# Combine weights of a mixture of experts: turned by VectorE and spread by DMA, instead of turned and spread by TensorE

## The chip, the cores and the metric

One core of a Trainium2 chip runs the whole program. The metric is device time in microseconds (us), the median of the runs shown. TensorE (PE, with its weight loads as PEld), VectorE (DVE), ScalarE (ACT) and GpSimd (POOL) compute; SyncE (SP) issues nearly all DMAs. The engines run their own instruction streams and meet at semaphores.

## The reference

The input x is 2 x 256 x 16 x 16, so 512 tokens of 256 channels. Two blocks are added to it; the change is in the first, a mixture of 8 experts behind a group norm:

```python
logits = x @ gate_w.T
probs = softmax(logits); rw, sel = top_k(probs, 2); rw = rw / sum(rw)
combine = sum(one_hot(sel, 8) * rw[..., None], axis=1)      # 512 tokens x 8 experts
for e in range(8):
    h = gelu(x @ w1[e].T) * (x @ w3[e].T)
    out = out + combine[:, e:e+1] * (h @ w2[e].T)
```

The second block is an attention over channels with a top-9 mask.

## The kernel before

Channels and hidden units lie on the partitions and tokens along the free dimension. Each fp32 product is made of three matmul passes over high and low parts (`w_hi`, `w_lo`, `xn_hi`, `xn_lo`, `h_hi`, `h_lo`). An expert has two halves f = 0, 1 of 128 hidden units; (e, f) names one half below. For a half:

- PE makes two products of 6 matmuls each, for gelu (bank `a_ps`) and for the factor beside it (`b_ps`), L666. This is `ab(e, s, f)`.
- ACT applies gelu (L481) and DVE multiplies by the other product: `ungated`, L1043, `multiply`.
- DVE multiplies by the combine weights of the expert, which must lie along the tokens and be the same on all 128 partitions (`gates`): `h`, L1052, `apply_gate`.
- ACT rounds it to `h_hi` (L437, `h_high`), and DVE subtracts to get `h_lo` (L941, `h_low`).
- PE multiplies by w2, 6 matmuls, L746 (`y`).
- For the next expert ACT rounds the weights to `w_hi` (L437; `ab_hi` 128x512, `y_hi` 128x256) and POOL subtracts to get `w_lo` (L289; `ab_lo`, `y_lo`).

The order on each engine is written out by hand. PE is one expert ahead: `ab` of (2,0) comes before `y` of (0,0). The routing (top 2 of the logits) runs on DVE while PE makes the products of experts 0 and 1, and ends with `combine`, 128 tokens on the partitions x 4 x 8. To become `gates` it goes two ways:

- Experts 0 and 1: PE turns `combine` by 4 transposes (`turn_combine`, L674), DVE splits the result into two parts (L1094, L941), PE spreads them over 128 partitions by two matmuls with a selector (`first_gates`, L732), and ACT and DVE copy one bank each (`gates_out`).
- Experts 2 to 7: ACT copies the turned rows (`rows_copy`), SP writes them to DRAM (L262), waits for the landing, and reads them back spread over the partitions by three DMAs (L267), behind the weight load of expert 3 (`load(3, 1)`, L258).

Of the kernel before, what the change touches and what calls it, by code (L numbers as in the profile page):

```python
# [28 lines left out]
P = 128  # L29
# [7 lines left out]
BLOCK = 32  # L37
EPS = 1e-5
# [11 lines left out]
SEL_LO = 32  # L50
# [4 lines left out]
def build_program(nc, x, w_moe, w_gate, w_attn, bias, out, gate_rows):  # L55
# [3 lines left out]
    with ExitStack() as ctx:  # L59
        def sb(name, shape, dt=F32):  # L60
            return ctx.enter_context(nc.sbuf_tensor(name, shape, dt))

        def sem(name):
            return ctx.enter_context(nc.semaphore(name))
# [11 lines left out]
        selector = sb("selector", [P, E])  # L76
        neg_ident = sb("neg_ident", [P, P], F32R)
        still = sb("still", [P, T], mybir.dt.bfloat16)
        selector_r = sb("selector_r", [P, E], F32R)
# [35 lines left out]
        combine = sb("combine", [P, TT, E])  # L115
        combine_t = sb("combine_t", [P, T], F32R)
        combine_rows = sb("combine_rows", [E, T])
# [46 lines left out]
        gate_bank = [bank[4], bank[6]]  # L164
# [12 lines left out]
        mean_mat_made, ident_made, selector_made = sem("mean_mat_made"), sem("ident_made"), sem("selector_made")  # L177
# [15 lines left out]
        zeroed, turned_ps = sem("zeroed"), sem("turned_ps")  # L193
        combine_hi_ready, combine_lo_ready = sem("combine_hi_ready"), sem("combine_lo_ready")
        selector_ready, gates_ps = sem("selector_ready"), sem("gates_ps")
        gates_ready = [sem(f"gates_ready{k}") for k in range(2)]
# [40 lines left out]

        def loads_of(e, s):

            return 16 if e < 3 else 8 * (e + s)  # L240

        @block.sync
        def _(sp):
            for q in range(B * CT):
                b, t = q // CT, q % CT
                sp.dma_start(x_sb[:, t, b, :], x_v[:, t, b, :]).then_inc(x_in[q], 16)  # L246
            sp.dma_start(w_raw[:, 0, 0:WAB], w_moe[0:P, 0:WAB]).then_inc(w_first, 16)
            sp.dma_start(gate_sb[:], w_gate).then_inc(gate_in, 16)
            sp.dma_start(w_raw[:, 0, WAB:WE], w_moe[0:P, WAB:WE]).then_inc(w_in[0], 16)
            sp.dma_start(w_raw[:, 1, :], w_moe[P:2 * P, :]).then_inc(w_in[1], 16)  # L250
            sp.dma_start(w_raw[:, 2, :], w_moe[2 * P:3 * P, :]).then_inc(w_in[2], 16)
            sp.dma_start(bias_sb[:], bias).then_inc(bias_in, 16)

            def load(e, s):
                spent = FT if e == 4 else FT * (e - 1)
                sp.wait_ge(wy_hi, spent)
                sp.wait_ge(wy_lo, spent)
                sp.dma_start(w_raw[:, s, :], w_moe[bass.ds(e * P, P), :]).then_inc(w_in[s], 16)  # L258

            load(3, 1)  # L260
            sp.wait_ge(rows_ready, 1)
            sp.dma_start(gate_rows, combine_rows[:]).then_inc(rows_out, 16)  # L262
            sp.wait_ge(rows_out, 16)
            for k in range(1, E // 2):
                pair = slice(2 * k, 2 * k + 2)
                spread = gate_rows[pair, :].rearrange("(o e) t -> o e t", o=1).to_broadcast([P, 2, T])
                sp.dma_start(gates[:, 2 * k * T:2 * (k + 1) * T].rearrange("p (e t) -> p e t", e=2),  # L267
                             spread).then_inc(gates_in[k], 16)
# [12 lines left out]
        def _(pool):  # L281
# [48 lines left out]
            table(selector[:], 0.0, (selector[:], 1.0, ALU.not_equal, 0, [[-1, E]], 1),  # L330
                  (selector[:], 1.0, ALU.not_equal, -SEL_LO, [[-1, E]], 1)).then_inc(selector_made, 1)
            for e in range(E):
                nc.gpsimd.memset(expert_no[:, :, e:e + 1], float(e)).then_inc(expert_no_made, 1)
            nc.gpsimd.memset(combine_t[:].bitcast(F32), 0.0).then_inc(zeroed, 1)
# [101 lines left out]
        def _(act):  # L436
# [52 lines left out]
            def gates_out(e):  # L489
                act.wait_ge(gates_ps, e + 1)  # L490
                copy(gates[:, e * T:(e + 1) * T], gate_bank[0][:]).then_inc(gates_ready[0], 1)

            def rows_copy():
                act.wait_ge(combine_lo_ready, 1)
                copy(combine_rows[:], turn_bank[0:E, :]).then_inc(rows_ready, 1)

            act.wait_ge(selector_made, 1)
            copy(selector_r[:], selector[:]).then_inc(selector_ready, 1)
# [25 lines left out]
            rows_copy()  # L524
            gates_out(0)
            h_high(0, 0, 0, reused=False)
            h_high(0, 0, 1, reused=False)
            gelu_a(1, 1)
# [102 lines left out]
        def _(pe):  # L631
# [27 lines left out]
            def ab_part(e, s, f, m, cols=WHOLE, before_last=None):  # L659
                ps, done = ((a_ps[f], a_done), (b_ps[f], b_done))[m]  # L660
                for k, t, w, xx in passes_of(e, s, f, m, cols):
                    if t == 0 and k == 2 and before_last:
                        before_last()
# [5 lines left out]
            def turn_combine():  # L669

                pe.wait_ge(ident_made, 1)
                pe.wait_ge(combine_ready, 1)
                for tt in range(TT):
                    last = nc.tensor.transpose(turn_bank[0:E, tt * P:(tt + 1) * P], combine[:, tt, :], ident[:])  # L674
                last.then_inc(turned_ps, 1)
# [51 lines left out]
            def first_gates():  # L727

                for part in (selector_ready, zeroed, combine_hi_ready, combine_lo_ready):
                    pe.wait_ge(part, 1)  # L730
                for k in range(2):
                    mm(gate_bank[k][:], selector_r[:, k:k + 1].to_broadcast([P, P]), combine_t[:],  # L732
                       start=True, stop=True).then_inc(gates_ps, 1)

# [26 lines left out]
            ab_part(1, 1, 0, 1, before_last=turn_combine)  # L761
# [164 lines left out]
        def _(dve):  # L926
# [118 lines left out]
            def apply_gate(e, s, f, cols=WHOLE, later=0, reused=True):  # L1045

                u = FT * e + f + later
                dve.wait_ge(ungated_ready, u + 1)
                if reused:
                    dve.wait_ge(h_hi_ready, u - 1)  # L1050
                    dve.wait_ge(h_lo_ready, u - 1 - later)
                tt_op(h[:, f, cols], ungated[:, s, f, cols], gates[:, bass.ds(e * T + cols.start, cols.stop - cols.start)],  # L1052
                      ALU.mult).then_inc(h_ready, 1)
# [50 lines left out]
            multiply(1, 1, 1, reused=False)  # L1104
            dve.wait_ge(gates_ready[1], 1)
# [59 lines left out]
            def mark_ninth(b):  # L1165

                r = CT * b
                for t in range(CT):
                    dve.wait_ge(eight_marked[t], b + 1)
                dve.wait_ge(zeroed, 2)  # L1170
# [116 lines left out]
```

## Time and profile before

| | |
|---|---|
| median of 3 runs | 103.71 us (103.55 to 103.78) |
| the profiled execution: its own time, its span | 103.75 us, 102.0 us |
| mean granted TensorE clock | 0.998 |
| busy in the span: PE, DVE, ACT, POOL | 95%, 74%, 52%, 56% |

The span runs from the first to the last instruction; 1.75 us of the execution's own time lie around it. All times of rows are counted from the start of the span. Instructions of one shape are not all shown with one length (a 128x512 `h` on DVE takes 0.68 to 1.68 us): a length can hold a wait inside the instruction, behind its semaphores.

### The profile page before, as it was taken

To read this page: it belongs to the slowest core of one execution; us is meant where nothing else is said; L and a number is where in the kernel's file an instruction comes from. 1 tells how busy PE (TensorE), PEld (TensorE's weight loads), DVE (VectorE), ACT (ScalarE), POOL (GpSimd) and SP (SyncE) were. 2 spreads that over 40 slices of the span, in tenths; PEclk is the share of its full clock that TensorE was granted. 3 is DMA by queue.
4 is the path that set the end of the run, shared out by engine and by line. 5 is a ranking of instruction groups with operands and counts; after the bars stand their busy time and mean duration, and the time that the engine had idled before them with its cause. 6 is when DMAs were issued, how large, how long until landed. Compare 5 with 4: busy or idle time off the path is not lost.

```text
span 102.0 us, 1749 instructions
## 1 busy us (share of the span) xinstructions
PE 96.6 (95%) x545; PEld 82.0 (80%) x545; DVE 76.0 (74%) x184; ACT 53.0 (52%) x114; POOL 56.9 (56%) x81
## 2 busy tenths in 40 slices
PE   5996999999999999999999999999999999999890
PEld 3666988778888888888888889899999788899770
DVE  1699477599766967966957662787797999998971
ACT  5149831546474373472562567635432955878430
POOL 6414795970283844834835739999722225468110
PEclk9999999999999999999999999999999999999999
DMA  2899300072996006305990000000000000000033
GB/s 62 241 306 400 126 0 0 3 217 106 265 383 275 0 3 161 157 0 188 421 403 16 0 0 0 0 0 6 0 0 0 3 0 6 0 0 0 0 103 103
DMA packets 3336, 10.09 MB, mean 99 GB/s; under 512 B 632, under 2 KB 1656, under 8 KB 3200
## 3 DMA queue, kind: packets, MB, share of 16 engines
q1 hardware_dynamic: 3040, 9.73, 27.5%
q10 hardware_dynamic: 288, 0.26, 0.8%
q8 instruction: 4, 0.07, 0.3%
q14 instruction: 4, 0.03, 0.1%
HBM read 9.45 MB, written 0.54 MB: 98 GB/s over the span
## 4 chain that ended last, share of the span: by engine, by line
PE 84%; DMA 4%; DVE 2%; SPq 2%; POOL 2%; issue 1%; ACT 1%; DVEq 0%; POOLq 0%
PE bank L666 41%; PE bank L746 22%; PE bank L834 6%; DMA w_raw<-w_moe 4%; PE bank L852 3%; PE bank L692 3%; PE bank L845 2%; PE bank L876 2%; PE bank L722 2%; SPq L246 2%; PE bank L898 1%; POOL v_lo L289 1%; PE bank L815 1%; ACT w_hi L437 1%; DVE expo L1213 0%
## 5 line engine op out<-in xcount | busy, mean ns | idle before, releaser
L289 POOL TENSOR_TENSOR w_lo<-w_raw,w_hi 128x256 fp32r<-128x256 f32 (+1 forms) x31 | 33.4, 1090 | 22.3 <-ACT w_hi L437 18.6
L437 ACT ACTIVATE h_hi<-h 128x512 fp32r<-128x512 f32 (+1 forms) x18 | 10.5, 585 | 27.6 <-DVE h L1052 27.6
L666 PE MATMUL bank<-xn_hi,w_hi 128*128 128x512 f32 (+1 forms) x68 | 19.7, 370 | 0.0
L666 PE MATMUL bank<-xn_lo,w_hi 128*128 128x512 f32 (+1 forms) x68 | 19.6, 370 | 0.0
L666 PE MATMUL bank<-xn_hi,w_lo 128*128 128x512 f32 (+1 forms) x68 | 19.5, 368 | 0.0
L1052 DVE TENSOR_TENSOR h<-ungated,gates 128x512 f32<-128x512 f32 (+1 forms) x18 | 18.9, 1057 | 0.4
L941 DVE TENSOR_TENSOR h_lo<-h,h_hi 128x512 fp32r<-128x512 f32 (+1 forms) x16 | 11.1, 698 | 9.3 <-ACT h_hi L437 9.2
L437 ACT ACTIVATE w_hi<-w_raw 128x512 fp32r<-128x512 f32 (+1 forms) x32 | 15.7, 512 | 0.3 <-PE bank L746 0.2
L1043 DVE TENSOR_TENSOR ungated<-gelu,bank 128x512 f32<-128x512 f32 (+1 forms) x18 | 11.3, 625 | 5.4 <-ACT gelu L481 4.1
L666 PEld LDWEIGHTS bank<-xn_hi,w_lo 128*128 128x128 f32 x68 | 12.2, 188 | 2.4
L666 PEld LDWEIGHTS bank<-xn_lo,w_hi 128*128 128x128 f32 x68 | 12.1, 188 | 2.3
L666 PEld LDWEIGHTS bank<-xn_hi,w_hi 128*128 128x128 f32 x68 | 12.1, 188 | 2.1
L481 ACT ACTIVATE gelu<-bank 128x512 f32<-128x512 f32 (+1 forms) x18 | 9.5, 535 | 4.7 <-DVE ungated L1043 2.2
L746 PE MATMUL bank<-h_hi,w_hi 128*128 128x256 f32 (+1 forms) x44 | 11.2, 336 | 0.0
L746 PE MATMUL bank<-h_lo,w_hi 128*128 128x256 f32 (+1 forms) x44 | 11.2, 335 | 0.0
L746 PE MATMUL bank<-h_hi,w_lo 128*128 128x256 f32 (+1 forms) x44 | 11.0, 331 | 0.0
L746 PEld LDWEIGHTS bank<-h_hi,w_hi 128*128 128x128 f32 x44 | 7.6, 189 | 1.1
L746 PEld LDWEIGHTS bank<-h_hi,w_lo 128*128 128x128 f32 x44 | 7.5, 189 | 0.9
L746 PEld LDWEIGHTS bank<-h_lo,w_hi 128*128 128x128 f32 x44 | 7.4, 189 | 0.9
L286 POOL TENSOR_TENSOR rstd<-variance,minus_half 128x2 f32<-128x2 f32 x4 | 2.9, 737 | 8.1 <-DVE variance L990 5.8
L637 PE MATMUL bank<-still 128*128 128x256 bf16 x34 | 6.2, 368 | 1.2 <-DVE still L1011 1.2
L289 POOL TENSOR_TENSOR wl_lo<-wl_raw,wl_hi 128x512 fp32r<-128x512 f32 x4 | 6.9, 1744 | 0.0
(154 smaller groups left out, 148.4 us busy)
## 6 DMA issues: line engine op xcount, KB each, us to landing
w_raw<-w_moe SPq DMA_DIRECT2D x7, 768.0 KB, 5.8
gates<-gate_rows SPq DMA_DIRECT2D x3, 512.0 KB, 5.1
wl_raw<-w_attn SPq DMA_DIRECT2D x1, 1024.0 KB, 8.0
x_sb<-x SPq DMA_DIRECT2D x4, 128.0 KB, 2.5
w_raw<-w_moe SPq DMA_DIRECT2D x1, 512.0 KB, 4.8
w_raw<-w_moe SPq DMA_DIRECT2D x1, 256.0 KB, 4.4
out<-expo SPq DMA_DIRECT2D x2, 128.0 KB, 1.7
out<-expo ACTq DMA_DIRECT2D x2, 128.0 KB, 1.7
```

The costliest lines, as they stand in the source:

```text
L289: nc.gpsimd.tensor_tensor(out_, whole, hi.bitcast(F32), ALU.subtract).then_inc(s, 1)
L437: copy = lambda out_, in_, **k: nc.scalar.activation(out_, in_, ACT.Copy, **k)
L481: nc.scalar.activation(gelu[:, f, cols], a_ps[f][:, cols], ACT.Gelu).then_inc(gelu_ready, 1)
L637: mm(into[:, 0:N], still[:, 0:P], still[:, 0:N], start=True, stop=True)
L666: last = mm(ps[:, cols], w, xx, start=(k == 0 and t == 0), stop=(k == 2 and t == CT - 1))
L692: return mm((a_ps, b_ps)[m][0][:, image(b)], w[:, 0, col:col + P], xx[:, t, b, :], start=(k == 0 and b == 0 and t == 0), stop=(k == 2 and ...
L746: done = mm(into(t), w[:, s, c:c + P], hh[:, s, f, cols], start=(t in first and k == 0), stop=(last and k == 2), skip_group_check=True)
L834: last = mm(qk_bank[b][n][:], xx[:, t, b, n * P:(n + 1) * P], w[:, c:c + 2 * C], start=(k == 0 and t == 0), stop=(k == 2 and t == CT - 1))
L852: return mm(s_bank[b][dt][:, 0:C], q[:, b, n, dt * P:(dt + 1) * P], kk[:, b, n, C:2 * C], **flags)
L941: tt_op(out_, whole, hi.bitcast(F32), ALU.subtract).then_inc(s, 1)
L1043: tt_op(ungated[:, s, f, cols], gelu[:, f, cols], b_ps[f][:, cols], ALU.mult).then_inc(ungated_ready, 1)
L1052: tt_op(h[:, f, cols], ungated[:, s, f, cols], gates[:, bass.ds(e * T + cols.start, cols.stop - cols.start)], ALU.mult).then_inc(h_ready, 1)
```

## The change

The turned weights no longer come from PE. `combine` is laid out as expert x tile of tokens along the free dimension, 32 columns, and one DVE transpose of 32x32 blocks turns it; partition 32k + 4e + t then holds 32 tokens of tile t and expert e. SP writes this to DRAM as (k, e, tile and token), 128 runs of 128 bytes. It then reads all experts' weights back: those of experts 0 and 1 by a DMA each (runs of 512 bytes, four for a partition), those of the pairs behind them by a DMA each (runs of 1 KB), with the load of expert 3 between the two. `apply_gate` reads `gates` through a view with runs of 32 elements.

```diff
-            load(3, 1)
             sp.wait_ge(rows_ready, 1)
-            sp.dma_start(gate_rows, combine_rows[:]).then_inc(rows_out, 16)
+            sp.dma_start(gate_rows.rearrange("k e q -> (k e q)").rearrange("(p i) -> p i", i=BLOCK),
+                         combine_rows[:]).then_inc(rows_out, 16)
             sp.wait_ge(rows_out, 16)
+            for e in range(2):
+                sp.dma_start(gates_of(0)[:, :, e, :], pair_of_rows(0)[:, :, e, :].to_broadcast([P, QT, P])
+                             ).then_inc(first_gates_in[e], 16)
+            load(3, 1)
             for k in range(1, E // 2):
...
-            rows_copy()
-            gates_out(0)
+            gelu_a(1, 1)
             h_high(0, 0, 0, reused=False)
             h_high(0, 0, 1, reused=False)
-            gelu_a(1, 1)
...
-            ab_part(1, 1, 0, 1, before_last=turn_combine)
+            ab_part(1, 1, 0, 1)
...
-            first_gates()
             ab_part(1, 1, 1, 1)
             ab(2, 0, 0)
-            for half in gates_ready:
-                pe.wait_ge(half, 1)
...
+                gate = gates_of(e // 2)[:, :, e % 2, :].rearrange("p k (t i) -> p t k i", i=BLOCK)
+                tt_op(by_quarter(h[:, f, cols]), by_quarter(ungated[:, s, f, cols]),
+                      gate[:, cols.start // P:cols.stop // P, :, :], ALU.mult).then_inc(h_ready, 1)
...
-            tt_op(combine[:], part1[:], part2[:], ALU.add).then_inc(combine_ready, 1)
+            tt_op(combine[:].rearrange("p e t -> p t e"), part1[:], part2[:], ALU.add).then_inc(combine_ready, 1)
+            dve.wait_ge(combine_ready, 1)
+            nc.vector.transpose(combine_rows[:], combine[:].rearrange("p e t -> p (e t)")).then_inc(rows_ready, 1)
             multiply(0, 0, 1, reused=False)
-            dve.wait_ge(turned_ps, 1)
-            dve.wait_ge(zeroed, 1)
-            nc.vector.tensor_copy(combine_t[0:E, :], turn_bank[0:E, :]).then_inc(combine_hi_ready, 1)
-            dve.wait_ge(combine_hi_ready, 1)
-            low(combine_t[SEL_LO:SEL_LO + E, :], turn_bank[0:E, :], combine_t[0:E, :], combine_lo_ready)
-            multiply(1, 1, 0, reused=False)
-            gates_out(1)
-            dve.wait_ge(gates_ready[0], 1)
+            for f in range(FT):
+                multiply(1, 1, f, reused=False)
+            dve.wait_ge(first_gates_in[0], 16)
             apply_gate(0, 0, 0, reused=False)
             apply_gate(0, 0, 1, reused=False)
             h_low(0, 0, 0, reused=False)
             h_low(0, 0, 1, reused=False)
-            multiply(1, 1, 1, reused=False)
-            dve.wait_ge(gates_ready[1], 1)
+            dve.wait_ge(first_gates_in[1], 16)
             apply_gate(1, 1, 0)
```

The selector tables, their setup on POOL and ACT, and a memset of `combine_t` on POOL go as well.

VectorE, from the first instruction behind `combine` to the last of expert 1, before (`ungated` is `multiply`, `h` is `apply_gate`):

```order
L1043 TENSOR_TENSOR ungated<-gelu,bank 128x512
L1094 CAST combine_t<-bank 8x512
L941 TENSOR_TENSOR combine_t<-bank,combine_t 8x512
L1043 TENSOR_TENSOR ungated<-gelu,bank 128x512
L1063 COPY gates<-bank 128x512
L1052 TENSOR_TENSOR h<-ungated,gates 128x512 x2
L941 TENSOR_TENSOR h_lo<-h,h_hi 128x512 x2
L1043 TENSOR_TENSOR ungated<-gelu,bank 128x512
L1052 TENSOR_TENSOR h<-ungated,gates 128x512
L941 TENSOR_TENSOR h_lo<-h,h_hi 128x512
L1052 TENSOR_TENSOR h<-ungated,gates 128x512
L941 TENSOR_TENSOR h_lo<-h,h_hi 128x512
```

The same place with the change (L1059 is the transpose, L1010 `multiply`, L1023 `apply_gate`, L908 `h_low`):

```order
L1059 STREAM_TRANSPOSE combine_rows<-combine 128x32
L1010 TENSOR_TENSOR ungated<-gelu,bank 128x512 x3
L1023 TENSOR_TENSOR h<-ungated,gates 128x512 x2
L908 TENSOR_TENSOR h_lo<-h,h_hi 128x512 x2
L1023 TENSOR_TENSOR h<-ungated,gates 128x512
L908 TENSOR_TENSOR h_lo<-h,h_hi 128x512
L1023 TENSOR_TENSOR h<-ungated,gates 128x512
L908 TENSOR_TENSOR h_lo<-h,h_hi 128x512
```

The multiplication of (1,1) now stands ahead of the first gate instead of behind the `h_lo` of expert 0.

SyncE's DMAs from the last load of the start on, before:

```order
L252 DMA bias_sb<-bias 128x2
L258 DMA w_raw<-w_moe 128x1536
L262 DMA gate_rows<-combine_rows 8x512
L267 DMA gates<-gate_rows 128x1024 x3
L258 DMA w_raw<-w_moe 128x1536 x3
```

And with the change:

```order
L250 DMA bias_sb<-bias 128x2
L262 DMA gate_rows<-combine_rows 128x32
L266 DMA gates<-gate_rows 128x4x128 x2
L256 DMA w_raw<-w_moe 128x1536
L271 DMA gates<-gate_rows 128x4x256 x3
L256 DMA w_raw<-w_moe 128x1536 x3
```

The write of the rows moves ahead of the load of expert 3, and two reads come in behind it.

## Rows read from the trace of the kernel before

**Rows 1.** The page's DMA rate in 40 equal slices of 2.55 us

```profile
GB/s 62 241 306 400 126 0 0 3 217 106 265 383 275 0 3 161 157 0 188 421 403 16 0 0 0 0 0 6 0 0 0 3 0 6 0 0 0 0 103 103
```

**Rows 2.** The chain of waits from 17 to 31 us: start, us, what

```profile
18.57 0.44 PE bank L674 x4
19.00 1.85 PE bank L666 x8
20.85 0.47 PE bank L732 x2
21.32 4.20 PE bank L666 x18
```

**Rows 3.** PE's timeline from 71 to 75 us: start, us, instructions merged

```profile
73.39 0.49 PE L746 MATMUL bank<-h_lo,w_hi 128*128 128x256 f32 x2
73.72 0.40 PE L746 MATMUL bank<-h_hi,w_hi 128*128 128x256 f32 x2
```

**Rows 4.** DVE's timeline from 20 to 36 us

```profile
21.96 1.53 DVE L1052 TENSOR_TENSOR h<-ungated,gates 128x512 f32<-128x512 f32 x2
...
24.80 0.68 DVE L1043 TENSOR_TENSOR ungated<-gelu,bank 128x512 f32<-128x512 f32 x1
25.40 0.68 DVE L1052 TENSOR_TENSOR h<-ungated,gates 128x512 f32<-128x512 f32 x1
26.79 0.69 DVE L941 TENSOR_TENSOR h_lo<-h,h_hi 128x512 fp32r<-128x512 f32 x1 [0.70 <-ACT h_hi L437]
27.39 0.69 DVE L1052 TENSOR_TENSOR h<-ungated,gates 128x512 f32<-128x512 f32 x1
...
34.27 1.68 DVE L1052 TENSOR_TENSOR h<-ungated,gates 128x512 f32<-128x512 f32 x1
```

**Rows 5.** ACT's timeline from 26 to 33 us

```profile
26.12 0.63 ACT L437 ACTIVATE h_hi<-h 128x512 fp32r<-128x512 f32 x1 [1.48 <-DVE h L1052]
26.92 0.42 ACT L437 ACTIVATE w_hi<-w_raw 128x256 fp32r<-128x256 f32 x1 [0.17 <-PE bank L746]
...
32.09 0.63 ACT L437 ACTIVATE h_hi<-h 128x512 fp32r<-128x512 f32 x1 [2.03 <-DVE h L1052]
32.62 0.40 ACT L437 ACTIVATE w_hi<-w_raw 128x256 fp32r<-128x256 f32 x1
```

**Rows 6.** POOL's timeline from 16 to 36 us

```profile
17.15 5.19 POOL L289 TENSOR_TENSOR w_lo<-w_raw,w_hi 128x512 fp32r<-128x512 f32 x5 [1.24 <-DVE combine L1090]
27.42 1.27 POOL L289 TENSOR_TENSOR w_lo<-w_raw,w_hi 128x256 fp32r<-128x256 f32 x1 [5.08 <-ACT w_hi L437]
...
33.10 2.29 POOL L289 TENSOR_TENSOR w_lo<-w_raw,w_hi 128x256 fp32r<-128x256 f32 x2 [1.68 <-ACT w_hi L437]
```

**Rows 7.** POOL's timeline from 60 to 76 us, first and last of ten joined instructions

```profile
60.58 3.45 POOL L289 TENSOR_TENSOR w_lo<-w_raw,w_hi 128x256 fp32r<-128x256 f32 x3 [1.60 <-ACT w_hi L437]
...
72.40 0.92 POOL L289 TENSOR_TENSOR h_lo<-h,h_hi 128x256 fp32r<-128x256 f32 x1
```

**Rows 8.** The waits of all engines: who for whom, total us, times, longest

```profile
DVE ungated L1043 <- PE bank L666: 0.9, 2, 0.6
```

**Rows 9.** DVE's timeline, `combine` at 16.9 us and a transpose at 82.3 us

```profile
16.88 0.19 DVE L1090 TENSOR_TENSOR combine<-part 128x32 f32<-128x32 f32 x1
...
82.28 0.20 DVE L982 STREAM_TRANSPOSE neg_mean<-mean_turned 128x32 f32<-128x32 f32 x1
```

**Rows 10.** SP's timeline from 18 to 30 us: DMA issues

```profile
21.08 0.35 SPq L262 DMA_DIRECT2D gate_rows<-combine_rows  x1
24.52 1.29 SPq L267 DMA_DIRECT2D gates<-gate_rows  x3
```

**Rows 11.** DMA issues of the page: count, KB each, median us from issue to landing

```profile
gates<-gate_rows SPq DMA_DIRECT2D x3, 512.0 KB, 5.1
...
x_sb<-x SPq DMA_DIRECT2D x4, 128.0 KB, 2.5
...
out<-expo SPq DMA_DIRECT2D x2, 128.0 KB, 1.7
```

More of the change, by code:

```diff
@@ L37 @@
 BLOCK = 32
+QT = P // BLOCK
 EPS = 1e-5
@@ L48 @@
 PIECE = 512
-SEL_LO = 32
 WARM = 34
@@ L75, in build_program @@
         euler = sb("euler", [P, TT])
-        selector = sb("selector", [P, E])
         neg_ident = sb("neg_ident", [P, P], F32R)
         still = sb("still", [P, T], mybir.dt.bfloat16)
-        selector_r = sb("selector_r", [P, E], F32R)
         stats = sb("stats", [P, CT, 6])
@@ L114, in build_program @@
         part2 = sb("part2", [P, TT, E])
-        combine = sb("combine", [P, TT, E])
-        combine_t = sb("combine_t", [P, T], F32R)
-        combine_rows = sb("combine_rows", [E, T])
+        combine = sb("combine", [P, E, TT])
+        combine_rows = sb("combine_rows", [P, BLOCK])
         gates = sb("gates", [P, E * T])
@@ L163, in build_program @@
         logit_bank, turn_bank, warm_bank = bank[4], bank[5], bank[3]
-        gate_bank = [bank[4], bank[6]]
         qk_bank = [bank[0:2], [bank[4], bank[7]]]
@@ L176, in build_program @@
         still_ready, tables = sem("still_ready"), sem("tables")
-        mean_mat_made, ident_made, selector_made = sem("mean_mat_made"), sem("ident_made"), sem("selector_made")
+        mean_mat_made, ident_made = sem("mean_mat_made"), sem("ident_made")
         expert_no_made = sem("expert_no_made")
@@ L192, in build_program @@
         exp_gap_ready, combine_ready = sem("exp_gap_ready"), sem("combine_ready")
[L193 to L196, printed above, removed]
+        zeroed = sem("zeroed")
+        first_gates_in = [sem(f"first_gates_in{e}") for e in range(2)]
         rows_ready, rows_out = sem("rows_ready"), sem("rows_out")
@@ L236, in tokens, with gates_of @@
             return a[:].rearrange("p t b n -> p t (b n)")
+        def gates_of(k):
+            return gates[:, 2 * k * T:2 * (k + 1) * T].rearrange("p (k e q) -> p k e q", k=QT, e=2)
         def loads_of(e, s):
@@ L258, in load, with pair_of_rows @@
                 sp.dma_start(w_raw[:, s, :], w_moe[bass.ds(e * P, P), :]).then_inc(w_in[s], 16)
+            def pair_of_rows(k):
+                return gate_rows[:, 2 * k:2 * k + 2, :].rearrange("(o k) e q -> o k e q", o=1)
+            sp.wait_ge(rows_ready, 1)
+            sp.dma_start(gate_rows.rearrange("k e q -> (k e q)").rearrange("(p i) -> p i", i=BLOCK),
+                         combine_rows[:]).then_inc(rows_out, 16)
+            sp.wait_ge(rows_out, 16)
+            for e in range(2):
+                sp.dma_start(gates_of(0)[:, :, e, :], pair_of_rows(0)[:, :, e, :].to_broadcast([P, QT, P])
+                             ).then_inc(first_gates_in[e], 16)
             load(3, 1)
-            sp.wait_ge(rows_ready, 1)
-            sp.dma_start(gate_rows, combine_rows[:]).then_inc(rows_out, 16)
-            sp.wait_ge(rows_out, 16)
             for k in range(1, E // 2):
[L265 to L268, printed above, removed]
+                rows = pair_of_rows(k).rearrange("o k e q -> o k (e q)").to_broadcast([P, QT, 2 * P])
+                sp.dma_start(gates_of(k).rearrange("p k e q -> p k (e q)"), rows).then_inc(gates_in[k], 16)
             load(4, 0)
@@ L487, in h_high @@
                 copy(h_hi[:, s, f, cols], h[:, f, cols]).then_inc(h_hi_ready, 1)
[L489 to L498, printed above, removed]
             act.wait_ge(ident_made, 1)
@@ L657, in passes_of, with ab_part @@
                         yield k, t, w[:, s, col:col + P], tokens(xx)[:, t, cols]
-            def ab_part(e, s, f, m, cols=WHOLE, before_last=None):
+            def ab_part(e, s, f, m, cols=WHOLE):
                 ps, done = ((a_ps[f], a_done), (b_ps[f], b_done))[m]
                 for k, t, w, xx in passes_of(e, s, f, m, cols):
-                    if t == 0 and k == 2 and before_last:
-                        before_last()
                     if t == 0 and k < 2:
@@ L667, in ab_part @@
                 last.then_inc(done, 1)
[L669 to L675, printed above, removed]
             def ab(e, s, f, cols=WHOLE, later=0, reused=True):
@@ L725, in route_logits @@
                 last.then_inc(logits_ps, 1)
[L727 to L733, printed above, removed]
             def y(e, s, f, into, cols=WHOLE, later=0, first=(), last=False, lo=None):
@@ L1051, in apply_gate, with by_quarter @@
                     dve.wait_ge(h_lo_ready, u - 1 - later)
-                tt_op(h[:, f, cols], ungated[:, s, f, cols], gates[:, bass.ds(e * T + cols.start, cols.stop - cols.start)],
-                      ALU.mult).then_inc(h_ready, 1)
+                def by_quarter(a):
+                    return a.rearrange("p (t k i) -> p t k i", k=QT, i=BLOCK)
+                gate = gates_of(e // 2)[:, :, e % 2, :].rearrange("p k (t i) -> p t k i", i=BLOCK)
+                tt_op(by_quarter(h[:, f, cols]), by_quarter(ungated[:, s, f, cols]),
+                      gate[:, cols.start // P:cols.stop // P, :, :], ALU.mult).then_inc(h_ready, 1)
             def h_low(e, s, f, cols=WHOLE, later=0, reused=True, ready=None):
@@ L1059, in h_low @@
                 low(h_lo[:, s, f, cols], h[:, f, cols], h_hi[:, s, f, cols], ready or h_lo_ready)
-            def gates_out(e):
-                dve.wait_ge(gates_ps, e + 1)
-                nc.vector.tensor_copy(gates[:, e * T:(e + 1) * T], gate_bank[1][:]).then_inc(gates_ready[1], 1)
             def each(col):
@@ L1169, in mark_ninth @@
                     dve.wait_ge(eight_marked[t], b + 1)
-                dve.wait_ge(zeroed, 2)
+                dve.wait_ge(zeroed, 1)
                 nc.vector.tensor_reduce(ninth[:, r:r + CT, 0], score8[:, r:r + CT, :], mybir.AxisListType.X,
@@ L1282 @@
     out = nc.dram_tensor("out", (B, C, N), F32, kind="ExternalOutput").ap()
-    gate_rows = nc.dram_tensor("gate_rows", (E, T), F32).ap()
+    gate_rows = nc.dram_tensor("gate_rows", (QT, E, P), F32).ap()
     build_program(nc, out=out, gate_rows=gate_rows, **args)
```

3 lines of the change are left out of this document (removed).

## The prediction, made before the change was run

> **What bounds the kernel now.** I read the chain of waits first, because it names the work that ended last. Nearly all of it is PE, and it holds the two pieces that go: the four transposes, 0.44 us, and the two spreading matmuls, 0.47 us [rows 2]. A reader who stops here expects 0.91 us. So I read PE's own timeline for waits too small for the chain to show. Near the end, at 73.39, two matmuls span 0.49 us where the pair of the same size behind them spans 0.40 [rows 3]. They multiply `h_lo` of (7,0), first image. POOL makes that `h_lo` in an instruction that ends at 72.40 + 0.92 = 73.32 [rows 7], 0.07 us before. So PE arrives there just as POOL does: a second chain runs as long as PE's, and the chain of waits shows only one of the two.
>
> Followed back, POOL works without a gap from 60.58 to 73.32, ten instructions, started by ACT's `w_hi` [rows 7]. Before that the second chain goes round once for each half: ACT rounds `h_hi`, ACT rounds weights, POOL subtracts them, and DVE's `h` ends 0.56 us after POOL does. In one round POOL ends at 33.10 + 2.29 = 35.39, and `h`, started at 34.27, ends at 35.95 [rows 4, 6]: 1.68 us where it takes 0.69 alone. It sits out POOL's instruction. DVE waits for PE in this loop only twice, 0.9 us in all [rows 8]; both are `ungated`, ahead of an `h` that POOL holds up anyway. So the second chain runs on its own clock. It starts with the first gated product, `h` of (0,0), and leaves the stretch of the change when `h` of (1,1) ends, 27.39 + 0.69 = 28.08 [rows 4]. I follow where that end goes; the run follows it.
>
> **The change part by part.**
>
> PE: 0.44 + 0.47 = 0.91 us less before `y` of (0,0). This is worth something only as far as the second chain comes earlier too; otherwise PE waits for it near 73 us.
>
> The transpose: `combine` ends at 16.88 + 0.19 = 17.07; a 128x32 transpose takes 0.20 [rows 9], so the rows are ready at about 17.3. It delays only the multiplication of (0,1), for which PE's next product is not due before 18.57, where the transposes stood. What is dropped on ACT, and the splitting on DVE, lay off both chains, but for what is counted next.
>
> The gates' way through DRAM: the write took 3.44 us from its issue at 21.08 to the next issue at 24.52 [rows 10], behind the load of expert 3, whose bytes fill those slices; at 17.3 the queues are empty [rows 1]. So it lies between the 1.7 us of a quiet store and that 3.44; I take 1.7, the row nearest to an empty queue: 19.0. The read of one expert, 256 KB, lies between 2.5 us (128 KB) and 5.1 (512 KB behind others) [rows 11]; I take 3.0, near the first, for the same reason: 22.0, with ends at 21.5 and 17.3 + 3.44 + 5.1 = 25.8. The second expert's read is issued 0.43 us later and is due at about 25.1 (below): with even 5.1 us it lands at 19.4 + 5.1 = 24.5.
> One page speaks against this part. The Trainium skill (DMA: Bandwidth & Descriptors, Specifications) says that transfers in pieces under 512 bytes make the DMA engine read, modify and write; the write now has runs of 128 bytes. [...]
>
> DVE up to the first `h`: PE ends the last product of (1,1) at 21.32 + 6 x 4.20 / 18 = 22.72 in the profile [rows 2], so at 22.72 - 0.91 = 21.81 now. With 0.1 us for the semaphore (0.04 to 0.08 between engines in [rows 4 to 6]) the multiplication of (1,1), now ahead of the gates, starts at 21.91. The `h` behind it follows 0.60 later, as 24.80 to 25.40 [rows 4]: **22.51**. The gates, due at 22.0, are then there. POOL's run, which held up the first `h` at 21.96, ends at 17.15 + 5.19 = 22.34 [rows 6], so it is out of the way.
>
> From there to `h` of (1,1): `h` ends at 23.20, ACT follows 0.04 later, and `h_lo` stands 0.67 after ACT's start (26.12 to 26.79), so at 23.91. Two `h_lo` at 0.60 each, then `h` of (1,0) at 25.11. ACT starts 0.72 later (25.40 to 26.12), at 25.83, `h_lo` at 26.50, and `h` of (1,1) at 27.10, ending 27.79 [rows 4, 5]. That is 0.29 us before 28.08: one multiplication of 0.60 has left the stretch, and the start is later.
>
> The strided view of the gates: below nothing would need fewer elements, and there are as many; above, unknown. I take zero. If each of some 14 `h` of the second chain cost 0.05 us more, it would be 0.7 us.
>
> The port: before, ACT's weight rounding in this stretch waited for PE, whose `y` it follows ("0.17 <- PE", at 26.92), so POOL asked at 27.42, 0.03 after `h` of (1,1) had started; that `h` took its plain 0.69, and POOL 1.27 for what takes some 0.7 [rows 4 to 6]. Now PE is 0.91 earlier and ACT does not wait: the rounding stands 0.53 behind `h_hi` (32.09 to 32.62) and POOL 0.48 behind that (33.10), so POOL asks at 25.83 + 0.53 + 0.48 = **26.84**. DVE is then inside `h_lo` of (1,0), 26.50 to 27.19, with `h` of (1,1) right behind it. If POOL, which has waited, goes first, it takes the 0.61 us that it needed behind `h` at 28.08 (27.42 + 1.27 = 28.69), from 27.19 to 27.80, and `h` ends 0.56 later, at 28.36. No row shows DVE with two such instructions in a row and POOL waiting. The ends are 27.79 (DVE goes on) and 28.36; every wait of this pair that the rows show ends at the holder's current instruction, so I take 28.36: 0.28 us later than 28.08.
> The Trainium skill (SBUF - State Buffer, Who interferes with whom) says that VectorE with two SBUF inputs and GpSimd share a read port, and that the one that starts first holds it for a whole instruction. No run here shows whom it favours when both want it. By the order of asking it would be POOL, and 28.36; by an owner that keeps it, 27.79.
>
> Loads: the load of expert 3 now stands behind two read issues of 0.43 us, and 512 KB, 1.3 us at the 400 GB/s of a full slice [rows 1]. It had landed by 24.52, since the write behind it had [rows 10]; 24.5 + 0.9 + 1.3 = 26.7, ahead of 28.08, before which ACT does not round expert 3. Later than that, it would cost its lateness. Cover for PE: it wants `h_hi` of (0,0) at 25.52 - 0.91 = 24.61 and has it at 23.87.
>
> Sum, against the profiled execution: 103.75 + 0.28 = 104.03. The median of the runs shown is 0.04 below that execution, so **104.0 us**.
>
> **The rivals.**
> DVE keeps the port (ends on the other side). Same start, but `h` of (1,1) ends at 27.79: 103.75 - 0.29 - 0.04 = 103.42. It decides between DVE's release at 27.19 and POOL's asking at 26.84: 0.35 us of slack, so the order is fairly sure and only the choice at the release is not.
> The first gates are late. Every 0.1 us past 22.51 delays the second chain by 0.1. With the read at 5.1 us the gates come at 24.1, 1.6 late, and give 105.6; with 4.0, 104.5. For it: four times the pieces for a partition. Against it: the empty queue.
> The gain stays. If the second chain has slack near 73 us that I do not see, PE's 0.91 counts: 102.8. Against it stands PE's wait at 73.39.
>
> **How the numbers follow.** POOL first 0.45, DVE first 0.27, late gates 0.18, PE's gain kept wholly or half 0.10. The range 103.2 to 104.9 leaves out the upper half of the late gates and most of the last case. The likeliest one's own is 103.8 to 104.3. A measurement of this kernel tells about 0.2%, 0.2 us, from no change: 104.0 lies just past it above and 103.42 below. From the cases, faster: 0.20 + 0.10; same: 0.07 + 0.15 + 0.01; slower: 0.30 + 0.17.
>
> **What the changed profile would show.** The first `h` starts near 22.5, straight behind `ungated` of (1,1); a gap there means late gates. POOL's first 128x256 after its run starts near 26.8, and the `h` behind it is 1.2 us long (POOL first) or 0.69 (DVE first). PE shows a wait of about an us between 70 and 74 us. I am wrong if PE has no such wait, or if `h` is longer than 0.69 where POOL is idle.

## The result, and the profile after

The change makes the kernel slower: 106.50 us (median of 6 runs, 106.29 to 106.77) against 103.65 before (6 runs), a ratio of 1.0277, 95% interval 1.0261 to 1.0293. The profiled execution took 106.48 us with a span of 104.7, so 2.7 us more span than before. 104.0 was predicted, with 104.9 as the upper end. The direction agrees, but mostly by another cause: the 0.28 us that the forecast rests on is in the measured time, and 2.36 us of late gates come on top of it.

The chain of waits of the changed kernel shows where the time went (start, us, what; `issue` is time for which the profile shows nothing that the engine waited for). Here it is from `combine` to PE's first `y`, and two gaps of PE between 70 and 74 us:

```profile
16.63 0.23 DVE combine L1057
...
16.88 0.22 DVE combine_rows L1059
...
17.12 1.41 DMA gate_rows<-combine_rows
...
18.54 6.30 DMA gates<-gate_rows
24.84 0.02 issue
24.87 0.70 DVE h L1023
25.57 0.02 issue
25.59 0.64 ACT h_hi L437
26.23 0.14 issue
...
70.01 0.59 issue
73.71 0.40 issue
```

The chain goes from DVE's `combine` and the transpose to the DMAs: the write of the rows, and then 6.30 us in which one expert's weights are read back. Only then do `h` and PE's first `y` follow. Before, the chain stayed on PE here [rows 2].

DVE's timeline, from the multiplication of (1,1) to `h` of (1,1):

```profile
21.81 0.69 DVE L1010 TENSOR_TENSOR ungated<-gelu,bank 128x512 f32<-128x512 f32 x1 [2.12 <-PE bank L652]
24.87 1.29 DVE L1023 TENSOR_TENSOR h<-ungated,gates 128x512 f32<-128x512 f32 x2 [2.37 <-DMA gates<-gate_rows]
26.26 1.30 DVE L908 TENSOR_TENSOR h_lo<-h,h_hi 128x512 fp32r<-128x512 f32 x2
27.54 0.69 DVE L1023 TENSOR_TENSOR h<-ungated,gates 128x512 f32<-128x512 f32 x1
28.93 0.69 DVE L908 TENSOR_TENSOR h_lo<-h,h_hi 128x512 fp32r<-128x512 f32 x1 [0.70 <-ACT h_hi L437]
29.54 1.23 DVE L1023 TENSOR_TENSOR h<-ungated,gates 128x512 f32<-128x512 f32 x1
```

The multiplication ends at 22.50, and DVE then stands still for 2.37 us until the gates land. `h` of (1,1) ends at 29.54 + 1.23 = 30.77, for 28.08 before [rows 4]: 2.69 us later, and the span grew by 2.7. Its length of 1.23 us, for 0.69 before, has its cause on POOL, as e5 will show. POOL's timeline, its run and the first 128x256 behind it:

```profile
16.92 5.19 POOL L292 TENSOR_TENSOR w_lo<-w_raw,w_hi 128x512 fp32r<-128x512 f32 x5 [1.27 <-DVE combine L1057]
29.28 0.94 POOL L292 TENSOR_TENSOR w_lo<-w_raw,w_hi 128x256 fp32r<-128x256 f32 x1 [7.17 <-ACT w_hi L437]
```

POOL asks at 29.28, inside DVE's `h_lo`, and ends at 30.22; `h` ends 0.55 later. Before, POOL asked just after `h` had begun [rows 6].

The DMA issues of the page name the size of the surprise (count, KB each, median us from issue to landing):

```profile
gates<-gate_rows SPq DMA_DIRECT2D x3, 512.0 KB, 10.8
gates<-gate_rows SPq DMA_DIRECT2D x2, 256.0 KB, 7.4
```

The read of half the size takes longer than the whole one did: 7.4 us for 256 KB against 5.1 us for 512 KB [rows 11].

### The profile page after: what moved, and what is told of

Same layout as the page of the kernel before. It is cut to its first block, busy times and chain, and to the rows that moved or that the text cites. A ratio compares the mean times of both kernels' runs of the same rounds, so it can differ in the third digit from the quotient of the medians.

```text
span 104.7 us, 1723 instructions
## 1 busy us (share of the span) xinstructions
PE 95.6 (91%) x539; PEld 81.2 (78%) x539; DVE 75.4 (72%) x182; ACT 51.5 (49%) x111; POOL 55.6 (53%) x77
## 4 chain that ended last, share of the span: by engine, by line
PE 67%; DMA 9%; DVE 9%; POOL 5%; issue 4%; ACT 1%; SPq 1%; DVEq 0%; POOLq 0%
PE bank L652 30%; PE bank L716 22%; DMA gates<-gate_rows 6%; PE bank L801 6%; PE bank L819 3%; POOL w_lo L292 3%; DMA x_sb<-x 2%; PE bank L812 2%; PE bank L843 2%; DVE xn_lo L974 2%; DMA gate_rows<-combine_rows 1%; PE bank L865 1%; SPq L244 1%; POOL v_lo L292 1%; POOL exp_gap L352 1%
## 5 line engine op out<-in xcount | busy, mean ns | idle before, releaser
L1023 DVE TENSOR_TENSOR h<-ungated,gates 128x512 f32<-128x512 f32 (+1 forms) x18 | 19.9, 1111 | 2.8 <-DMA gates<-gate_rows 2.4
L652 PE MATMUL bank<-xn_hi,w_hi 128*128 128x512 f32 (+1 forms) x68 | 19.8, 372 | 1.0 <-issue 1.0
L652 PE MATMUL bank<-xn_hi,w_lo 128*128 128x512 f32 (+1 forms) x68 | 19.6, 369 | 0.0
L652 PE MATMUL bank<-xn_lo,w_hi 128*128 128x512 f32 (+1 forms) x68 | 19.6, 369 | 0.0
L908 DVE TENSOR_TENSOR h_lo<-h,h_hi 128x512 fp32r<-128x512 f32 (+1 forms) x16 | 11.1, 697 | 9.3 <-ACT h_hi L437 9.2
L1010 DVE TENSOR_TENSOR ungated<-gelu,bank 128x512 f32<-128x512 f32 (+1 forms) x18 | 11.2, 624 | 8.3 <-ACT gelu L481 4.2
L625 PE MATMUL bank<-still 128*128 128x256 bf16 x34 | 5.2, 328 | 1.2 <-DVE still L978 1.2
```

Source lines behind the costliest of these rows:

```text
L625: mm(into[:, 0:N], still[:, 0:P], still[:, 0:N], start=True, stop=True)
L908: tt_op(out_, whole, hi.bitcast(F32), ALU.subtract).then_inc(s, 1)
L1010: tt_op(ungated[:, s, f, cols], gelu[:, f, cols], b_ps[f][:, cols], ALU.mult).then_inc(ungated_ready, 1)
L1023: tt_op(by_quarter(h[:, f, cols]), by_quarter(ungated[:, s, f, cols]), gate[:, cols.start // P:cols.stop // P, :, :], ALU.mult).then_inc(h ...
```

## The experiments

Each ran beside the kernel before on the same chip. Where no interval is given, a kernel ran once.

**e1: the same reads from rows of their own.**

```diff
+            own = w_moe[5 * P:6 * P, 0:2 * QT * P].rearrange("p (k e q) -> p k e q", k=QT, e=2)
             for e in range(2):
-                sp.dma_start(gates_of(0)[:, :, e, :], pair_of_rows(0)[:, :, e, :].to_broadcast([P, QT, P])
-                             ).then_inc(first_gates_in[e], 16)
+                sp.dma_start(gates_of(0)[:, :, e, :], own[:, :, e, :]).then_inc(first_gates_in[e], 16)
```

> The reads for experts 0 and 1 keep their shape (512 runs of 512 bytes each) and their place behind the landed write, but each partition reads its own row of the weights instead of all partitions reading the same four runs. The weights of experts 0 and 1 are then other numbers. Shared-address theory (many engines reading the same few runs of DRAM is what made the landing 6.3 us): the first landing falls to 2.5 to 3.3 us, the first h starts at about 22.5, and the time is about 104.0. Piece-count theory (512 pieces for a DMA are what is slow): the landing stays at about 6.3 us and the time at 106.5. Fresh-data theory (reading what was just written is slow): like the first, 104.0.

Measured: 104.04 us, before 103.67. The DMA rate over the window from 18 to 26 us, in 40 slices of 0.2 us, first of the changed kernel:

```profile
GB/s 61 0 0 0 0 0 0 3 84 95 84 82 84 64 69 49 36 41 44 41 44 46 64 133 159 161 213 243 259 274 236 264 172 210 274 264 253 259 187 246
```

and of e1:

```profile
GB/s 47 35 0 0 0 0 0 0 18 177 261 307 266 323 202 274 315 297 218 266 220 366 351 246 246 338 338 399 282 266 399 374 276 230 220 210 241 220 266 251
```

Both kernels issue the same pieces, 512 runs of 512 bytes for an expert, and the load of expert 3 behind them. With a row of its own for each partition the rate is 177 to 323 GB/s from 19.8 us until the first read lands at 21.69; when all partitions read the same four runs it sinks to 36 to 95 for the three us from 19.6. So the number of pieces alone, which the prediction gave as the reason for the late rival, does not make the read late. DVE's first `h` in e1 needs no wait:

```profile
21.97 0.69 DVE L1010 TENSOR_TENSOR ungated<-gelu,bank 128x512 f32<-128x512 f32 x1 [2.12 <-PE bank L652]
22.58 1.29 DVE L1023 TENSOR_TENSOR h<-ungated,gates 128x512 f32<-128x512 f32 x2
```

**e2: shared reads of old data.** All partitions read the same four runs, but out of a weight matrix that nobody has just written.

```diff
+            flat = w_moe.rearrange("r c -> (r c)")[5 * P * WE:5 * P * WE + QT * E * P]
+            one = flat.rearrange("(o k e q) -> o k e q", o=1, k=QT, e=E)
             for e in range(2):
-                sp.dma_start(gates_of(0)[:, :, e, :], pair_of_rows(0)[:, :, e, :].to_broadcast([P, QT, P])
+                sp.dma_start(gates_of(0)[:, :, e, :], one[:, :, e, :].to_broadcast([P, QT, P])
```

> All partitions read the same four runs of 512 bytes for each expert, spaced as in the change, but from the weights in DRAM, which nothing in the run has written. The weights of experts 0 and 1 are then other numbers. Shared-address theory: landing about 6.3 us, time 106.5. Fresh-data theory: landing 2.5 to 3.3 us, time about 104.0. Piece-count theory: 6.3 us, 106.5.

Measured: 106.86 us, and DVE's first `h` as late as in the changed kernel:

```profile
25.29 1.29 DVE L1025 TENSOR_TENSOR h<-ungated,gates 128x512 f32<-128x512 f32 x2 [2.46 <-DMA gates<-w_moe]
```

That the rows had just been written plays no part. That all partitions share the short runs does.

**e3: one shared run of 2 KB.**

```diff
-            return gates[:, 2 * k * T:2 * (k + 1) * T].rearrange("p (k e q) -> p k e q", k=QT, e=2)
+            order = "p (k e q) -> p k e q" if k else "p (e k q) -> p k e q"
+            return gates[:, 2 * k * T:2 * (k + 1) * T].rearrange(order, k=QT, e=2)
...
+            flat = gate_rows.rearrange("k e q -> (k e q)")
             for e in range(2):
-                sp.dma_start(gates_of(0)[:, :, e, :], pair_of_rows(0)[:, :, e, :].to_broadcast([P, QT, P])
-                             ).then_inc(first_gates_in[e], 16)
+                run = flat[e * T:(e + 1) * T].rearrange("(o n) -> o n", o=1)
+                sp.dma_start(gates[:, e * T:(e + 1) * T], run.to_broadcast([P, T])).then_inc(first_gates_in[e], 16)
```

> The reads for experts 0 and 1 take one run of 2 KB for each partition from the freshly written rows, the same run for all partitions; the weights then come in another order than the tokens. A fourth of the pieces, the same bytes, the same sharing. Piece-count theory: landing about 3 us, time about 104.0. Shared-address theory in its strict form (the rate at one run is what limits, 256 KB at about 80 GB/s): landing 4.5 to 6.3 us, time 105 to 106.5; if a longer run spreads over more of the memory, 3 to 4 us. Fresh-data theory: about 6 us.

Measured: 103.88 us. The first read landed at 21.88, 3.34 us behind its issue at 18.54, and `h` stands straight behind `ungated`:

```profile
22.41 1.29 DVE L1025 TENSOR_TENSOR h<-ungated,gates 128x512 f32<-128x512 f32 x2
```

The rows are shared as before, but a partition reads 2 KB at once; that is enough.

**e6: one read for both experts, in shared runs of 1 KB.**

```diff
-            for e in range(2):
-                sp.dma_start(gates_of(0)[:, :, e, :], pair_of_rows(0)[:, :, e, :].to_broadcast([P, QT, P])
-                             ).then_inc(first_gates_in[e], 16)
+            rows = pair_of_rows(0).rearrange("o k e q -> o k (e q)").to_broadcast([P, QT, 2 * P])
+            sp.dma_start(gates_of(0).rearrange("p k e q -> p k (e q)"), rows).then_inc(first_gates_in[0], 16)
...
-            dve.wait_ge(first_gates_in[1], 16)
+            dve.wait_ge(first_gates_in[0], 16)
```

> The changed kernel, but experts 0 and 1 are read by one DMA in runs of 1 KB, four for a partition, 512 KB in all. If the shared runs are limited by the number of reads (256 KB took 512 reads of 512 bytes and 6.3 us, of which some 3 us is the way of any DMA, so that reads and not bytes count), the 512 reads of twice the size land after about the same 4.6 to 6.3 us, so at 23.1 to 24.8, and the kernel takes 104.7 to 106.4. If they are limited by bytes, 512 KB at 41 to 82 GB/s takes over 6.4 us and the kernel is slower than the changed one, 107 or more. If 1 KB is long enough to read like rows of their own, 22.5 and 104.0.

Measured: 106.03 us. The step of the read in the chain of waits of e6,

```profile
18.59 5.93 DMA gates<-gate_rows
```

and its DMA rate over the same window from 18 to 26 us as above:

```profile
GB/s 82 1 0 0 0 0 0 0 97 184 189 189 174 148 123 108 118 77 128 92 77 108 128 200 143 251 246 307 410 374 358 430 369 492 343 389 420 333 353 384
```

Twice the bytes in the same 512 reads took 5.93 us, no longer than the 6.30 of the changed kernel, and from 20 to 22 us the rate is about twice that of the changed kernel. So the bytes do not set the time of this first read: 512 shared reads took 5.93 to 6.30 us at either size, 128 shared reads (e3) 3.34.

The number of shared reads alone does not set it either. The reads of the other three pairs in e6 have the same shape as its first: 512 runs of 1 KB, four for all partitions, 4 KB apart in DRAM. From 26 to 29 us they have the DMA engines to themselves:

```profile
DMA packets 1088, 1.08 MB, mean 360 GB/s; under 512 B 33, under 2 KB 1088, under 8 KB 1088
```

Without the 33 packets under 512 bytes, 1055 runs were read in 3 us, so 512 of them in about 1.5 us (an estimate from this line). What the runs show is narrower, then: the first reads behind empty queues are slow when all partitions share short runs. Whether it is the 4 KB from run to run, the DMA engines all starting on the same runs, or some other part of the memory or of these engines was not tried.

**e4: the gates of the first two experts on time.** Their reads are issued at the start, from the weight matrix, so they are there long before 22.5; everything else is the change.

```diff
+            own = w_moe[5 * P:6 * P, 0:2 * QT * P].rearrange("p (k e q) -> p k e q", k=QT, e=2)
+            for e in range(2):
+                sp.dma_start(gates_of(0)[:, :, e, :], own[:, :, e, :]).then_inc(first_gates_in[e], 16)
...
-            for e in range(2):
-                sp.dma_start(gates_of(0)[:, :, e, :], pair_of_rows(0)[:, :, e, :].to_broadcast([P, QT, P])
-                             ).then_inc(first_gates_in[e], 16)
```

> The reads for experts 0 and 1 are issued at the start of the program from the weights in DRAM, each partition its own row, so that no engine ever waits for them; all else is the change. The weights of experts 0 and 1 are then other numbers. If only the lateness of the first gates separates the forecast from the measured time: first h at about 22.2 to 22.5, h of (1,1) of about 1.2 us because POOL goes first, end of it near 28.3, and a time of about 104.0 (ratio 1.002 to 1.004). If the strided view or something else in the change costs on its own: the lateness of 2.4 us goes but the time stays above 104.5. If PE's gain counts after all: 102.8.

Measured: 104.09 us (10 runs), ratio 1.0036, 1.0004 to 1.0068. DVE's timeline:

```profile
22.66 1.28 DVE L1023 TENSOR_TENSOR h<-ungated,gates 128x512 f32<-128x512 f32 x2
24.05 1.29 DVE L908 TENSOR_TENSOR h_lo<-h,h_hi 128x512 fp32r<-128x512 f32 x2
25.26 0.69 DVE L1023 TENSOR_TENSOR h<-ungated,gates 128x512 f32<-128x512 f32 x1
26.64 0.69 DVE L908 TENSOR_TENSOR h_lo<-h,h_hi 128x512 fp32r<-128x512 f32 x1 [0.70 <-ACT h_hi L437]
27.25 1.23 DVE L1023 TENSOR_TENSOR h<-ungated,gates 128x512 f32<-128x512 f32 x1
```

Without the late gates the forecast holds: `h` of (1,1) ends at 28.48 (28.36 was forecast), and the kernel takes what was forecast. The transpose, the strided view and the order of the change cost nothing more.

**e5: e4, and POOL asks behind `h` of (1,1).**

```diff
+            pool.wait_ge(h_ready, 2 * FT)
             for f in range(FT):
                 y_lo(2, 0, f, raw=2)
```

> The kernel of e4 (gates of experts 0 and 1 read at the start, out of w_moe, so their numbers are others), and POOL waits for the fourth h, that of (1,1), before it subtracts the first 128x256 weights of expert 2. If the port is what makes that h 1.23 us long (POOL, which has waited, goes first), h is 0.69 us, ends about 0.55 earlier than in e4, near 27.95, and the kernel takes 103.5. If the 1.23 us has another cause, h keeps its length and the kernel takes 104.1 or, with POOL later, more.

Measured: 103.57 us (10 runs), ratio 0.9989, 0.9967 to 1.0012, so 0.5 us less than e4 (the two intervals just touch). DVE's `h` of (1,1), in an execution in which `combine` stood 0.38 later than in e4:

```profile
27.64 0.68 DVE L1024 TENSOR_TENSOR h<-ungated,gates 128x512 f32<-128x512 f32 x1
```

and POOL's instruction behind it:

```profile
28.41 0.74 POOL L292 TENSOR_TENSOR w_lo<-w_raw,w_hi 128x256 fp32r<-128x256 f32 x1 [5.63 <-DVE h L1024]
```

Counted from `combine`, `h` of (1,1) ends at 11.05 us, for 11.59 in e4. So the 0.55 us in `h` are POOL's, and an order that keeps POOL back takes them away.

**e7: a mended version.** An expert's tokens lie in one run (the rows are written by four DMAs of 32 partitions), reads go in runs of 2 and 4 KB, the gates are read without a strided view, and POOL waits as in e5.

```diff
-            sp.dma_start(gate_rows.rearrange("k e q -> (k e q)").rearrange("(p i) -> p i", i=BLOCK),
-                         combine_rows[:]).then_inc(rows_out, 16)
+            tokens_of_k = gate_rows.rearrange("e (t k i) -> k (e t) i", k=QT, i=BLOCK)[k]
+            engine.dma_start(tokens_of_k, combine_rows[k * BLOCK:(k + 1) * BLOCK, :]).then_inc(done, 16)
...
+                sp.dma_start(gates[:, e * T:(e + 1) * T], gate_rows[e:e + 1, :].to_broadcast([P, T])
```

> The transpose on DVE stays. The rows are written as (expert, token) by four DMAs of 32 partitions, two from SP and two from ACT, so that an expert's 512 tokens lie in one run of 2 KB; experts 0 and 1 are read by a DMA each in such runs, the pairs behind them in runs of 4 KB, the gates are read without a strided view, and POOL waits for h of (1,1) as in e5. If shared short runs were what made the gates late and the port what made h long, the first gates land near 22.3, h of (1,1) ends near 27.8, and the kernel takes 103.3 to 103.6, 0.1 to 0.4 faster than before and 3 faster than the changed one. If the four writes land late, the kernel is as much later, 104 to 105.

Measured: 103.75 us (12 runs), ratio 0.9992, 0.9969 to 1.0016: some 2.8 us faster than the change, and the same as before, not faster. Its profiled execution had the gates 0.35 us late:

```profile
23.07 1.29 DVE L1025 TENSOR_TENSOR h<-ungated,gates 128x512 f32<-128x512 f32 x2 [0.35 <-DMA gates<-gate_rows]
```

**e8: e7 without POOL's wait.**

```diff
-            pool.wait_ge(h_ready, 2 * FT)
```

> The kernel of e7 without POOL's wait. By the port, h of (1,1) is 1.23 us long and the kernel 0.5 us slower than e7, about 104.0. If the port does not matter, it is as fast as e7.

Measured: 104.13 us (10 runs), ratio 1.0033, 1.0013 to 1.0053; `h` of (1,1) is 1.23 us long again. Together with e7 it says the same of POOL's order as e4 and e5; these two intervals just touch as well.

**e9, e10, e11: a shorter second chain?** In e7 PE's first `y` starts 0.79 us earlier than before (24.73 for 25.52), and yet the kernel is no faster. These three make two moves in the tail, e9 on e7, e10 on the kernel before, e11 on the changed kernel (`wl` are weights of the second block, which ACT and POOL split in four pieces; `wl_low(k)` is POOL's subtraction of piece k):

```diff
             for f in range(FT):
+                gelu_a(LAST - 1, f)
                 wl_high(2 * f)
                 wl_high(2 * f + 1)
-                gelu_a(LAST - 1, f)
...
-                for k in (2 * f, 2 * f + 1):
...
+                for k in ((0, 1), (2,))[f]:
+                    wl_low(k)
                 y_lo(LAST, 1, f, raw=2)
...
                 low(h_lo[:, 1, 0, image(b)], h[:, 0, image(b)], h_hi[:, 1, 0, image(b)], last_lo_ready[0])
+                if b == 0:
+                    wl_low(3)
```

> The kernel of e7, and the second chain is made shorter far behind the change: ACT applies gelu of expert 6 ahead of the four roundings of wl instead of behind two of them each, and POOL subtracts the last of the four wl pieces behind h_lo of (7,0), first image, instead of ahead of it. If PE's 0.91 us is lost only because the second chain is as long as PE's, PE now runs through from its first y, which starts 0.79 earlier than before, and the kernel takes 102.8 to 103.1. If the gain is lost elsewhere, it stays with e7 at 103.7.

> The kernel before with the same two moves and nothing of the change. PE is its bound and waits for the second chain by under 0.1 us in all, so the moves bring 0 to 0.1: 103.6 to 103.7. If the moves are good by themselves and have nothing to do with PE's 0.91, it gains as much as e9.

> The changed kernel with the same two moves. Its second chain is 2.7 us late at h of (1,1), but its PE only 0.85 (first y at 26.37 for 25.52 before). If two chains compete, the shorter second one leaves PE's lateness: 104.5 to 104.8, 1.8 faster than the changed kernel. If everything behind the late gates is simply shifted, it stays at 106.4.

Measured: e9 103.67 us (ratio 0.9992, 0.9971 to 1.0013), e10 103.87 (1.0009, 0.9987 to 1.0030), e11 106.92 (1.031, 1.0261 to 1.036). None of the three gained, though e9 was expected at 102.8 to 103.1 and e11 at 104.5 to 104.8 if the moves shortened the second chain: they did not. The trace of e9 shows two places where PE's lead still goes. PE waits ahead of the second image of (7,0):

```profile
71.48 0.47 PE L662 MATMUL bank<-xn_hi,w_hi 128*128 128x256 f32 x2 [0.27 <-issue]
```

In the code this product waits for `ungated` of (7,0), first image. DVE's timeline has it third below, ending at 71.38, behind an `h_lo` of 1.01 us and an addition to the accumulator `x_sb`. The last row is an `h` that the moved wl piece on POOL holds up, 1.07 us for 0.42 in e7; the sums of the first image stand behind it:

```profile
69.44 1.01 DVE L918 TENSOR_TENSOR h_lo<-h,h_hi 128x512 fp32r<-128x512 f32 x1 [0.70 <-ACT h_hi L444]
70.38 0.68 DVE L1082 TENSOR_TENSOR x_sb<-bank,x_sb 128x512 f32<-128x512 f32 x1
70.98 0.40 DVE L1020 TENSOR_TENSOR ungated<-gelu,bank 128x256 f32<-128x256 f32 x1
...
73.91 1.07 DVE L1029 TENSOR_TENSOR h<-ungated,gates 128x256 f32<-128x256 f32 x1
```

**e12, e13: those two places mended**, e12 on e9, e13 on e10, the kernel before:

```diff
-                if b == 0:
+                if b == 1:
                     wl_low(3)
...
-                    if e == LAST - 1:
+                    if e == LAST - 1 and f == 0:
                         add_acc(f)
...
                 apply_gate(LAST, 1, f, image(0))
+            add_acc(1)
```

> The kernel of e9 with its two places mended at which PE still gave its lead back: the last wl piece now stands behind both h_lo of (7,0) on POOL, so that it does not hold h of the second image (1.07 us in e9 for 0.42 in e7), and DVE adds the second half of the accumulator behind the two h of (7, first image) instead of ahead of the first ungated, for which PE waited 0.27 us. If PE's lead of 0.7 is lost only there, the kernel takes 103.1 to 103.4, 0.3 to 0.6 faster than before. If it is lost further on, in the norm of the first image, where PE and DVE wait for each other, it stays at 103.6.

> The kernel before with the same moves as e12 and nothing of the change. PE has no lead to keep there, so it takes 103.6 to 103.7, and the difference to e12 is what the way through DMA saves PE.

Measured: e12 103.00 us (7 runs), ratio **0.9933**, 0.9905 to 0.9962; e13 103.62 (12 runs), 1.0001, 0.9977 to 1.0026. The tail's order alone brings nothing, since PE has no lead there; with the lead of the way through DMA it brings 0.6 us. e12 beats both kernels. Its chain of waits runs through the tail without a wait of PE:

```profile
24.60 2.75 PE bank L726 x12
...
69.43 1.43 PE bank L726 x12
70.86 1.51 PE bank L662 x12
72.38 1.44 PE bank L726 x12
73.82 1.44 PE bank L662 x12
75.26 0.71 PE bank L726 x6
...
78.64 2.71 PE bank L811 x10
```

One table sums it up; `combine` starts between 16.63 and 17.38 us, so times are counted from there.

| profiled execution of | `h` of (1,1) ends | PE's first `y` | PE's first product behind the tail | from `y` to there |
|---|---|---|---|---|
| before | 11.20 | 8.64 | 62.53 | 53.89 |
| after | 14.14 | 9.74 | 65.45 | 55.71 |
| e4 | 11.59 | 7.85 | 62.90 | 55.05 |
| e7 | 11.49 | 7.87 | 62.81 | 54.94 |
| e9 | 11.04 | 7.84 | 62.47 | 54.63 |
| e12 | 11.19 | 7.85 | 61.89 | 54.04 |
| e13 | 11.18 | 8.74 | 62.53 | 53.79 |

The last column tells how much of PE's lead over before is lost on the way: 1.16 us in e4, 1.05 in e7, 0.74 in e9, and 0.15 in e12. Between the times of the second and the fourth column lie 51.3 to 51.4 us in every row but that of e12, where it is 50.7: until the tail's order was mended, the chain that ends in `h` of (1,1) told when the kernel would end, whatever PE's first `y` did. (In before both chains arrive nearly together, as the prediction read it. In e13 PE alone is the bound: with the 50.7 of e12 its `h` would allow 61.9, and its 62.53 is that of before.)

## Why the prediction was right or wrong

- **The read of the first expert: wrong, and the step that failed.** The prediction took 3.0 us "near the first, for the same reason", an empty queue; it took 6.30 (landing 24.84 for 22.0). The rows it was sized from, 2.5 us for 128 KB and 5.1 for 512 KB, were reads in which each partition had rows of its own, or shared ones in long runs; they do not bound 512 short reads of the same four runs. The queue was empty, as the prediction said, and the read was slow all the same. What was shown: shared short runs as the first read took 6.30 us, rows of their own 2.98 (e1), one shared run of 2 KB 3.34 (e3). Why the DMA engines are slow at it stays open. With the measured `h` at 24.87 the prediction's own sum gives 104.03 + 24.87 - 22.51 = 106.39, for the measured 106.48: this one term accounts for the miss.
- **The range.** The prediction wrote down an end for this landing that held, 25.8, and then let the rival of the late gates go no further than 24.1, with 0.18 of the chances, and cut the range in the middle of it. Its reason for that rival, four times the pieces, is not enough for it: e1 has as many and is on time.
- **Every 0.1 us past 22.51 costs 0.1: right.** `h` of (1,1) moved by 2.69 and the span by 2.7.
- **The transpose and the write: right.** 0.21 us for the transpose (0.20 forecast), 1.41 for the write with its issue (1.7). The Trainium skill (DMA: Bandwidth & Descriptors, Specifications) has transfers in pieces under 512 bytes read, modified and written; the write, 16 KB in pieces of 128 bytes, landed 0.3 us sooner than the quiet store of 128 KB before [rows 11], so no cost of it shows here.
- **DVE up to the first `h`, and the strided view: right.** `ungated` of (1,1) started at 21.81 (21.91 forecast), and with the gates there `h` follows at 22.58 (e1) and 22.66 (e4), for 22.51. `h` with the strided view took 0.69 us where POOL was idle, as before.
- **The load of expert 3, moved behind the reads: right.** ACT shows no wait for it in the changed kernel, where everything behind the gates is late, nor in e1, where the gates are on time: there it was issued at 19.87 and landed 6.5 us later, at about 26.3 (26.7 forecast).
- **POOL goes first: right.** In after, e1, e2, e3, e4, e6, e8 and e11 POOL asks inside `h_lo` and the `h` behind it is 1.23 us; e5, e7, e9 and e12, where POOL asks later, show 0.68 or 0.69. The rival in which DVE keeps the port never occurred. The Trainium skill (SBUF — State Buffer, Who interferes with whom) says "Issue order, not op shape, decides who blocks"; these traces agree: POOL, which asked while DVE's first instruction ran (26.99 in e4), went ahead of the second.
- **PE's 0.91 us is not gained: right, its place only roughly.** The changed kernel shows PE waiting 0.59 + 0.40 us between 70 and 74, but its agreement with "about an us" is in part luck, as its second chain is 2.69 late and PE's first `y` 0.85. e4 is the cleaner case: PE loses 1.16 us behind its first `y`, and the kernel is no faster. The prediction saw the second chain end in POOL's `h_lo` of (7,0). e9 shows that it is not POOL and ACT alone that hold PE: DVE's `ungated` behind an addition, and an `h` held by POOL, do as well. Only when these were moved too (e12) did 0.6 of the 0.91 count. By the table PE's first `y` is 0.79 earlier in e12 than before, and 0.64 of that is left behind the tail; where the rest goes was not followed.

## What to carry to other kernels

A spread of a few rows of DRAM over 128 partitions cannot be priced by its bytes alone: the same 256 KB took 6.30 us in shared runs of 512 bytes and 3.34 in one shared run of 2 KB. If an engine waits for the first such read, try a layout in which each partition reads its row in one run, even if the write then takes several DMAs (e7). Where a cost is bounded from two sides by rows of another kind, the range has to reach to the far bound. And work taken off the bounding engine was worth nothing here until the second chain's order was changed where the two meet again; e7 without that order and the old kernel with it (e13) showed that neither brings the time alone.

## What the runs showed of the hardware

- First reads, behind empty queues, of the same four 512-byte runs of DRAM by all 128 partitions ran at 36 to 95 GB/s (after, from 19.6 us on), against 177 to 323 for runs of the same size in rows of their own (e1). 512 shared reads took 6.30 us with 512 bytes each and 5.93 with 1 KB, 128 shared reads of 2 KB took 3.34. Shared reads of 1 KB further behind ran at 360 GB/s (e6, 26 to 29 us).
- DMAs issued behind the slow reads are held up already at their issue: the three pair reads took SP 4.14 us to issue in the changed kernel and 4.60 in e2, for 1.64 in e3 and 2.42 in e1.
- POOL, asking while DVE's `h_lo` ran (at 29.28 in the changed kernel, 26.99 in e4), went ahead of the `h` that follows `h_lo` without a gap: that `h` took 1.23 us, for 0.69 where POOL asked later.
